# Norms of the removal keys ahead of the transposition, and prefix matrices spread by halves

### What does this kernel compute?

```python
removal_k = k * rem_mult
replacement_k = k * (1.0 + (iclr - 1.0) * iclr_mix)
kn = rmh / jnp.maximum(jnp.linalg.norm(rmh, axis=-1, keepdims=True), 1e-12)   # rmh: removal_k by heads
...
def step(wkv, x):
    d, a, knt, rk, vt, rt = x
    tmp = jnp.einsum('bhj,bhjk->bhk', a * knt, wkv)
    wkv = d[..., None] * wkv - knt[..., None] * tmp[:, :, None, :] + vt[..., None] * rk[:, :, None, :]
    return (wkv, jnp.einsum('bhij,bhj->bhi', wkv, rt))
...
def _L0_ffn_ref(x, ...):
    g = jnp.einsum('bsh,ehf->ebsf', x, w_gate)
    u = jnp.einsum('bsh,ehf->ebsf', x, w_up)
    expert_out = jnp.einsum('ebsf,efh->ebsh', silu(g) * u, w_down)
    out = jnp.einsum('ebsh,bse->bsh', expert_out, cw)
```

### What does the change do?

- Removal keys: VectorE makes them from the bank, in `kk` (two operations); GpSimd keeps their squares. TensorE sums the squares by heads (`norms`, two matmuls of 128x16); VectorE bounds, inverts and widens the sums; TensorE turns them back (two of 128x128); VectorE multiplies them into the keys in channel layout (`unit_keys`), ahead of `relay`.
- `relay` no longer transposes the squares. The first prefix step of a pass reads its keys from `lanes`; the copy in `keys_near` serves from the second step on.
- The two turns at the end of the prefix are separate. The prefix matrices are spread in four pieces, each for half of the chunks and half of the columns; VectorE copies piece 1, ScalarE the others. The first chain of links waits for pieces 0 and 1, the second for 2 and 3.
- `TIMES`, `LEAD` and `WARM` have new values, so the order on the engines differs; the fillers ahead of the first spread are 36 after prefix step (2, 2) in place of 5 that wait for nothing.

```diff
-BH, KH, VS, RK, SQ, END, RR = 0, STEPS, 2 * STEPS, 3 * STEPS, 4 * STEPS, 5 * STEPS, 5 * STEPS + 1
+BH, KH, VS, RK, END, RR = 0, STEPS, 2 * STEPS, 3 * STEPS, 4 * STEPS, 4 * STEPS + 1
 RELAY = RR + STEPS
+SQ = RELAY
...
-        ("mid_T", 0): (14, None), ("mid_T", 1): (25, None), ("gate", 0): (2, None), ("spread", 0): (5, None), ("blocks",): (59, None),
-        ("back",): (57, None), ("back_T",): (10, None), ("o_hid",): (4, None), ("o_out",): (1, None), ("ffn", 4): (8, None),
-        ("route", 4): (3, None)}
+        ("mid_T", 0): (11, None), ("mid_T", 1): (27, None), ("gate", 0): (2, None), ("spread", 0): (36, ("cut", 2, 2)),
+        ("blocks",): (60, None), ("back",): (56, None), ("back_T",): (5, None), ("o_hid",): (2, None), ("o_out",): (3, None),
+        ("ffn", 4): (12, None), ("route", 4): (3, None)}
...
-    op("dve", "turned", (0,), ("cut",) + END_OF_PREFIX, gathered_by(*END_OF_PREFIX))
+    op("dve", "turned", (0,), ("cut",) + END_OF_PREFIX, ("turned", 1))
+    op("dve", "turned", (3,), gathered_by(*END_OF_PREFIX))
+    op("dve", "turned", (2,), ("hop_copy", NC - 2))
...
-            op("dve", "link_mul", (u, c), ("chain_in", 3), ("link", u, c - 1) if c else ("chain_start",))
+            op("dve", "link_mul", (u, c), *(() if c else (piece_in(2 * u + 1), ("chain_in", 2 * u), ("turned", 3))), ("link", u, c - 1) if c else ("chain_start",))
...
+        def keys_of(k, n, first):
+
+            return (near if n else lambda slot: lane(PREFIX[k], slot))(first + STEPS - 1 - n)
+
+        def piece(n):
+
+            cs, js = slice(HALF * (n // 2), HALF * (n // 2 + 1)), slice(N // 2 * (n % 2), N // 2 * (n % 2 + 1))
+            return chain[:, cs, :, js].rearrange("p c i j -> p j i c")
...
                 pool.wait_ge(*done("kk", q))
-                if q - 1 == OWN_PASS:
-                    pool.wait_ge(*done("bonus_sum"))
-                step.inc(pool.tensor_tensor(rem[:], kk[:], col("rem").broadcast_to((P, TOK)), ALU.mult))
-                step.wait()
                 pool.tensor_tensor(field(SQ), steps(rem[:]), steps(rem[:]), ALU.mult).then_inc(S["remove"], 1)
...
+            def norms(q, back):
+
+                if not back:
+                    pe.wait_ge(*done("remove", q))
+                    take("norms", q)
+                else:
+                    pe.wait_ge(*done("key_norms", q))
+                dst = bank("norms", q)
+                for i in range(TILES):
+                    if back:
+                        ins = mm(tile(dst, i), tile(norms_wide, i), ident[:])
+                    else:
+                        ins = mm(dst[:, TOK + i * H:TOK + (i + 1) * H], tile(fields[:, SQ:SQ + STEPS, :].rearrange("p s c -> p (s c)"), i), head_sum[:])
+                ins.then_inc(S["norms"], 1)
...
-                mm(dst[:, 0:TOK], pick[:, 2 * n, :], fin_T)
-                mm(dst[:, TOK:2 * TOK], pick[:, 2 * n + 1, :], fin_T).then_inc(S["spread"], 1)
+                for j in range(N // 2):
+                    ins = mm(dst[:, P * j:P * (j + 1)], pick[:, N // 2 * (n % 2) + j, :], fin_T.rearrange("p (i c) -> p i c", c=NC)[:, :, HALF * (n // 2):HALF * (n // 2 + 1)])
+                ins.then_inc(S["spread"], 1)
...
+                    step.inc(dve.scalar_tensor_tensor(out=rem[:], in0=src, scalar=col("rem"), in1=here, op0=ALU.mult, op1=ALU.mult))
+                    ins = dve.tensor_tensor(kk[:], src, here, ALU.mult)
...
-                here = lanes[:, q % 2].rearrange("p s (h i) -> p (s h) i", h=HL)
-                dve.wait_ge(*done("relay", q))
-                step.inc(dve.tensor_reduce(key_sums[:], here[:, SQ * HL:(SQ + STEPS) * HL, :], AX_X, ALU.add))
-                step.wait()
-                step.inc(dve.tensor_scalar(key_sums[:], key_sums[:], 1e-24, None, ALU.max))
+                dve.wait_ge(*done("norms", q, 0))
+                step.inc(dve.tensor_scalar(key_sums[:], bank("norms", q)[:, TOK:TOK + TILES * H], 1e-24, None, ALU.max))
                 step.wait()
                 step.inc(dve.reciprocal(key_sums[:], key_sums[:]))
                 step.wait()
-                keys_here = here[:, KH * HL:(KH + STEPS) * HL, :]
-                dve.tensor_tensor(keys_here, keys_here, key_sums[:].unsqueeze(2).broadcast_to((P, STEPS * HL, N)), ALU.mult).then_inc(S["key_norms"], 1)
+                dve.wait_ge(*done("tok_kv", q))
+                dve.tensor_copy(norms_wide.rearrange("p (x j) -> p x j", j=N), key_sums[:].unsqueeze(2).broadcast_to((P, TILES * H, N))).then_inc(S["key_norms"], 1)
+
+            def unit_keys(q):
+
+                dve.wait_ge(*done("norms", q, 1))
+                dve.wait_ge(*done("kk", q))
+                dve.tensor_tensor(field(SQ), steps(bank("norms", q)[:, 0:TOK]), steps(rem[:]), ALU.mult).then_inc(S["unit_keys"], 1)
```

More of the change, by code:

```diff
@@ L91 @@
 W_AT = [12.0, 14.2, 16.4, 18.6, 20.8, 23.0, 25.2, 27.4]
-TIMES = {"expand": 2.3, "hop": 0.42, ("hop", NC - 1): 0.3, "unfold": 0.37 + FILL, "hop_copy": 0.28, ("hop_copy", NC - 1): 0.5, ("turned", 1): 0.73, ("turned", 2): 0.45, "late_blocks": 0.42, "stitch": 0.45, "stitch_copy": 0.28, ("link_mul", 1): 0.3, ("link", 1): 0.295, "keys_copy": 0.6, "hidden": 0.68, ("link_mul", 0): 0.235, ("link", 0): 0.23, "deposit": 0.72, "value_mul": 0.62,
+TIMES = {"piece_in": 0.95, ("turned", 0): 0.42, ("turned", 3): 0.68, "expand": 2.94, "hop": 0.46, ("hop", NC - 1): 0.3, "unfold": 0.42 + FILL, "hop_copy": 0.28, ("hop_copy", NC - 1): 0.5, ("turned", 1): 0.73, ("turned", 2): 0.62, ("blocks", 1): 0.42, "stitch": 0.45, "stitch_copy": 0.28, ("link_mul", 1): 0.3, ("link", 1): 0.295, "keys_copy": 0.6, "hidden": 0.68, ("link_mul", 0): 0.235, ("link", 0): 0.23, "deposit": 0.72, "value_mul": 0.73,
@@ L93 @@
          "carry_mul": 0.42, "deposit_mul": 0.62, "add": 0.605, "cut": 0.42, "cut_mul": 0.42, "add_pool": 0.72, "carry": 0.41, "value": 0.41,
          "decays": 1.7, "squash": 1.6, "chain_in": 1.09, "w_high": 1.05, "gelu_low": 0.98, "weigh": 0.62, ("change", 0): 0.42, "change": 0.86,
-         "added": 0.72, "summed": 1.02, "removed": 0.685, "exp": 0.46, "relay": 1.54, "key_norms": 1.47, "readout": 0.72, "combine": 1.19,
-         "remove": 1.31, "mix": 4.5, "outer": 0.62, ("scaled", 0): 0.45, "scaled": 0.68, "bh": 1.1, "through": 5.0, ("inner", 2): 1.11, "inner": 1.4,
+         "added": 0.72, "summed": 1.02, "removed": 0.74, "exp": 0.46, "relay": 1.25, ("norms", 0): 0.42, "norms": 0.42, "key_norms": 0.99, "unit_keys": 0.43, "readout": 0.72, "combine": 1.19,
@@ L105 @@
          ("r", 1): 0.84, ("r", 2): 1.05, "mid_T": 0.44, "mid_out": 1.06, "ffn_T": 0.44, "route": 0.49, "bias_sum": 1.5, "front_T": 0.44,
-         "hid_low": 1.03, "hid_kv": 1.03, "tok_low": 1.03, "tok_kv": 1.9, "hid_own": 1.03, "tok_own": 1.46, "bonus_sum": 0.7, "spread": 1.03,
+         "hid_low": 1.03, "hid_kv": 1.03, "tok_low": 1.03, "tok_kv": 1.9, "hid_own": 1.03, "tok_own": 1.46, "bonus_sum": 0.7, "spread": 1.05,
          "blocks_T": 0.3, "onto_own": 0.7, "back_turn": 0.44, "back_T": 0.44, "o_hid": 1.03, "o_out": 2.0}
@@ L130 @@
 NEAR = 0.1
-TWO_PORTS = {"restart", "link_mul", "removed", "scaled", "change", "fin", "key_norms", "bh", "kh", "rk", "mix",
+TWO_PORTS = {"restart", "link_mul", "removed", "scaled", "change", "fin", "bh", "kh", "rk", "mix",
              "in_norm", "ffn_norm", "front_norm", "inner", "scan", "w_low_dve", "y0", "through", "back_out", "gated", "bonus_mul"}
@@ L147 @@
 LOAD = 1.38
[L149 to L154, removed]
[3 rows of a table removed]
-        ("op", "silu", 25): 1431, ("op", "tok_low", 0): -1031, ("op", "tok_low", 2): -1002, ("op", "wo_copy"): -3997, ("prefix", 1): -1184,
-        ("restart", 1): 1911, ("rk", 2): -1653, ("silu", 1): -435, ("silu", 3): 308, ("tok_low", 2): -93, ("tokens", 1): -2786,
-        ("up", 4): -868, ("value", 1): 699, ("weigh", 1): 893}
+LEAD = {"bh": -1655, "bias_sum": 64, "bonus": 1329, "combine": -1575, "cut": 410, "decays": -2911, "deposit_mul": 17, "down": -2353,
+        "experts": -1992, "ffn_T": 2240, "ffn_norm": -1026, "ffn_rstd": -744, "front_norm": 1173, "hid_kv": 1878, "hid_low": 2313,
+        "hop_copy": 635, "kh": -780, "log": -33, "logits": -1210, "norms": -1219, "own_copy": 1347, "prefix": -155, "silu": -750,
+        "tok_kv": 300, "tok_low": 570, "up": 337, "value": -321, "vs": -455, "weights": -4443, "wo_copy": -1000, ("bh", 1): 1137,
+        ("bh", 3): 572, ("deposit", 0): -291, ("deposit_mul", 1): 2281, ("down", 1): -221, ("experts", 0): 1714, ("experts", 2): -1603,
+        ("experts", 3): -1088, ("ffn_norm", 3): 461, ("ffn_stats", 3): 477, ("front", 2): -3283, ("gate", 0): 318, ("hid_low", 3): -511,
+        ("hidden", 2): -1000, ("in_norm", 1): -1591, ("in_stats", 2): -2187, ("logits", 3): 333, ("mid_T", 1): 533, ("mid_out", 0): -1258,
+        ("mid_out", 2): -712, ("op", "add", 21): 441, ("op", "down", 15): 916, ("op", "down", 29): -548, ("op", "front_T", 2): -692,
[4 rows of a table added]
```

(56 more changed lines are left out.)

64 lines of the change are left out of this document (35 added, 29 removed), and 7 rows, old and new, of the table LEAD.

### What did one profiled run look like?

The page is one execution under the profiler, slowest core; times in us unless marked ns, Lnnn a source line. Parts: engine busy times, 40 slices in busy tenths (PEclk is TensorE's granted clock), DMA queues, the critical chain, the costliest instruction groups (busy, mean ns, idle before and its releaser), DMA issues. The chain is left out here.

```text
span 344.0 us, 6748 instructions; the slowest of 8 cores (341.0 to 344.0 us)
## 1 busy us (share of the span) xinstructions
PE 326.5 (95%) x2473; PEld 313.5 (91%) x2473; DVE 244.7 (71%) x630; ACT 153.0 (44%) x283; POOL 139.4 (41%) x199
## 2 busy tenths in 40 slices
PE   8898899999999999999999999979989999789996
PEld 8688799999999999999998999869989999589996
DVE  3688867444436999899999998968973978244433
ACT  0961326325579477953277534382114020352220
POOL 3296992000111376665343369976960000100000
PEclk9999899999999999999999999695558999999999
DMA  6995000000000000000000000000000000000000
GB/s 156 320 328 209 3 0 3 3 0 2 0 2 0 2 3 0 3 0 3 0 2 0 3 1 2 0 3 0 1 2 0 0 3 2 0 2 0 2 0 17
DMA packets 3776, 9.24 MB, mean 27 GB/s; under 512 B 672, under 2 KB 1312, under 8 KB 3616
## 3 DMA queue, kind: packets, MB, share of 16 engines
q1 hardware_dynamic: 3456, 8.54, 7.8%
q10 hardware_dynamic: 288, 0.28, 0.3%
HBM read 8.69 MB, written 0.13 MB: 26 GB/s over the span
## 5 line engine op out<-in xcount | busy, mean ns | idle before, releaser
L1258 PE MATMUL bank<-z_hi,w_lo 128*128 128x256 f32 x320 | 99.5, 311 | 0.7 <-DVE h_buf L1679 0.4
L1258 PE MATMUL bank<-z_lo,w_hi 128*128 128x256 f32 x320 | 90.5, 283 | 0.0
L1258 PE MATMUL bank<-z_hi,w_hi 128*128 128x256 f32 x320 | 90.3, 282 | 0.0
L1258 PE MATMUL bank<-w_down,h_buf 128*128 128x128 f32 x640 | 83.6, 275 | 0.0
L1110 ACT ACTIVATE s_buf<-bank 128x512 f32<-128x512 f32 x80 | 47.5, 598 | 81.0 <-PE bank L1258 80.3
L1679 DVE TENSOR_TENSOR h_buf<-s_buf,bank 128x512 f32<-128x512 f32 x80 | 54.6, 682 | 37.7 <-PE bank L1258 31.8
L1258 PEld LDWEIGHTS bank<-w_down,h_buf 128*128 128x128 f32 x640 | 77.7, 191 | 0.0
L1258 PEld LDWEIGHTS bank<-z_hi,w_lo 128*128 128x128 f32 x320 | 61.3, 192 | 1.7 <-issue 0.6
L1258 PEld LDWEIGHTS bank<-z_hi,w_hi 128*128 128x128 f32 x320 | 61.4, 192 | 0.3
L1258 PEld LDWEIGHTS bank<-z_lo,w_hi 128*128 128x128 f32 x320 | 60.8, 190 | 0.0
L1258 PE MATMUL bank<-ident 128*128 128x128 f32 x430 | 55.3, 290 | 1.6 <-POOL early L921 1.6
(11 more groups left out here) (239 smaller groups left out, 520.9 us busy)
## 6 DMA issues: line engine op xcount, KB each, us to landing
ring<-in_gate_up SPq DMA_DIRECT2D x4, 512.0 KB, 8.6
w_down<-in_down SPq DMA_DIRECT2D x8, 256.0 KB, 10.9
pack<-in_pack SPq DMA_DIRECT2D x1, 1164.5 KB, 17.8
lanes<-in_gate_up SPq DMA_DIRECT2D x2, 512.0 KB, 11.8
x<-in_x SPq DMA_DIRECT2D x4, 128.0 KB, 4.8
fields<-in_gate_up SPq DMA_DIRECT2D x1, 512.0 KB, 14.0
work<-in_gate_up SPq DMA_DIRECT2D x1, 512.0 KB, 15.8
keep<-in_mask SPq DMA_DIRECT2D x1, 384.0 KB, 18.0
```

Source lines behind the costliest of these rows:

```text
L1258: return pe.matmul(dst, lhs, rhs, start=start, stop=stop, **kw)
```

### How long did it take before?

| what | before |
|---|---|
| median of 3 runs | 345.84 us (344.93 to 346.11) |
| the profiled execution | 346.05 us |
| its span on the slowest core | 344.0 us |
| TensorE busy | 326.5 us (95%) |
| VectorE busy | 244.7 us (71%) |
| ScalarE busy | 153.0 us (44%) |
| GpSimd busy | 139.4 us (41%) |
| mean granted TensorE clock, by core | 0.940 to 0.950 |

### What was expected?

Bound by TensorE, busy nearly throughout until about 200 us, then from about 226 us by a VectorE chain; 2.3 + 0.3 + 4.8 + 1 - 2.3, about 6 us, taken as 5.3 for the clock: 340.5 us, 336.5 to 344.3.

### Faster or slower?

Run time went up by 3.7%.

The changed kernel took 359.08 us where 345.79 was measured for the kernel before beside it, a ratio of 1.0371 (95% interval 1.0339 to 1.0404). The prediction was 340.5 us, 336.5 to 344.3, with 0.11 for slower. Ratios here are to the kernel before on the same chip and leave disturbed executions out (one of the four of the changed kernel, at 377.33 us, stands in its median).

What follows compares the result with a forecast made beforehand.

Steps and rivals of the forecast that it cites:

- The first steps' keys come at once, 2.3 us, and a shorter transposition, 0.3 us: After the last pass's restart: first carry product no longer held, about 2.3 us gained; relay transposes fewer fields, 0.3 us less.
- The new work of the norms hides beside ScalarE's decays: On VectorE's chain ahead of the last relay: the new norm work should run beside ScalarE's decays, with no cost priced.
- the first two terms: In the last pass: 2.3 us from the first carry product's inputs being ready at once, 0.3 us from a shorter relay.
- From the end of the last prefix step to the first link 3.7 us in place of 8.5, with fillers holding the clock: Last cut to first link: turn 0.45, two spreads about 2.1, copy 1.1; 3.7 us, so 4.8 less.
- The early half's start gives 1 us more: Links after the prefix: the first half's links start ahead of the late ones, perhaps 1 us more gained.
- Added matmuls, 0.8 us a pass, 2.3 us: TensorE's full stretch: four small and four full matmuls per pass, about 0.8 us, cost 2.3 us over three passes.
- The way to a slower kernel: the 36 fillers behind late hops, held by 8 us or more, 350 us: Before the first spread: half clock until hops end near 253 us, fillers hold it 8 us or more; slower had 0.11.

### Why was the prediction wrong?

The forecast was 340.5 us, 5.3 faster; the kernel took 359.1, 12.8 us slower by the ratio (1.0371). The largest single cause is the 36 filler matmuls ahead of the first spread of the prefix matrices: with 5 in their place and all else kept the kernel took 352.8 us, so by the ratios they cost 6.3 of the 12.8. Of these, 5.1 us lie between the last prefix step and the join; the other 1.2 are a fall of TensorE's clock in the last expert pass that the slowest core escaped with 5 fillers. The 36 fillers wait for an early prefix step, but TensorE works in order, and it reached them only at 260.8, behind the hops (the chain of small matmuls over the own chunks), which ran at half clock from about 236 us on. They held TensorE until 270.3, while the matrices were ready at 263.2.

The second cause is the way of the key norms over VectorE, TensorE and VectorE in this order of work: with the norms put back into the lanes, behind the transposition as in the kernel before, and the fillers left in, the kernel took 354.2 us, 3.8 faster by the ratios. Part of it is a lock between VectorE and GpSimd: near 200 us the new copy that widens the norms took 2.30 us where it needs 0.29, beside GpSimd's expansions (products of 128x1024 for the hops, about 3 us each). TensorE waited 3.2 us for it and then ran at half clock to about 209 us. Moving the first two expansions behind that copy was worth 1.4 us (ratio 1.0330 for 1.0371, hardly clear of noise), and with the 5 fillers 8.2 us together (350.4 us).

The last 4.6 us stay open. With both edits the slowest core starts the last pass's scan of the decays 2.3 us later than in the kernel before, and from there to the transposition to the lanes it takes 11.3 us in place of 4.9; 4.3 us are won back behind it. Freeing the last pass's copy and turning its norms back one hop earlier cut the 11.3 to 9.0 us and gained no time (350.5 us), as the next expansion then held the restart. With the norms in the lanes the stretch is still 8.8 us. So the new planned order is the suspect for the rest, and no run put the old order back.

Point by point:

- *The first steps' keys come at once, 2.3 us, and a shorter transposition, 0.3 us.* Right in size, near enough. The first product of the prefix steps follows the restart at once instead of 2.4 us later, but takes 0.73 us for 0.42, and the transposition takes 1.27 us for 1.55.
- *The new work of the norms hides beside ScalarE's decays.* This step failed. From the last scan to the transposition it is 10.9 us in place of 4.9. The norms' turn back was ready for TensorE at 239.6 us, stood behind hops at half clock until 241.9, and VectorE waited 2.4 us for it. The norms were put on an engine with an ordered queue, inside the chain that sets the end. In the last pass this ate what the first two terms gave: with the norms put back into the lanes it was 2.1 us less ahead of the transposition and 2.0 more behind it. The rest of the 6.0 us was there without the new way of the norms too.
- *From the end of the last prefix step to the first link 3.7 us in place of 8.5, with fillers holding the clock.* This step failed most. It took 10.8 us. The fillers did bring the clock back (1.00 from 264 us on), and the spread took 3.7 us instead of 5.7, but it started 7.0 us later for it. With 5 fillers the gap is 5.5 us: the rest of the idea was right and sized 1.8 us too well, as the spread then runs at half clock (3.8 us from its start to VectorE's copy, where two spreads were put at 2.1).
- *The early half's start gives 1 us more.* It gives nothing: VectorE's order puts one product of the late half behind the first of the early one, so the early half stands until the late one is in. From the late half's first product to the join it is 14.3 us, against 13.9 before. The halves and the split turn alone, put into the kernel before, won 2.1 us up to the join and 1.0 us of time (345.0 us, ratio 0.9971).
- *Added matmuls, 0.8 us a pass, 2.3 us.* The size held for the matmuls themselves: in the first two passes, at full clock, they kept TensorE for 0.84 and 0.73 us. It held by luck. Both prices, 0.14 and 0.25 us, count one of the two records that each matmul has, and the 0.25 stands in a stretch with a granted clock of 0.50, not at full clock; the slips nearly cancel. What failed is the step from their length to the delay: the statistics of the last pass start 5.3 us later on the slowest core (5.6 by the medians). Moving the expansions took 2.0 of the 5.6 back and putting the norms back into the lanes 1.5. Even if the two add up, 2.1 us are neither, and they stay open with the order of work.
- *The way to a slower kernel: the 36 fillers behind late hops, held by 8 us or more, 350 us.* This was the mechanism, at 7.1 us in the trace. The fault was to give slower only 0.11. The rows of the kernel before spoke for it: the hops stood at half clock until 253 us, and nothing in the change made them faster. Started from the clock those rows show, 31 more fillers behind the hops could only be late. It also let the norms cost no more than the length of their matmuls, which is part of why even its 350 us was 9 us short.

The Trainium skill, "SBUF — State Buffer", section "SBUF: two separate sides", says that VectorE and GpSimd share a pair of ports under an exclusive lock. It names a VectorE operation in a two-port mode, or one with two inputs in SBUF against a GpSimd operation that reads SBUF; whichever of the two starts first keeps the pair for its whole instruction, and the other is blocked. The traces agree in part. The copy ended with GpSimd's expansion (203.5 and 203.3 us) and fell from 2.30 to 0.29 us when the expansion was moved; small reductions and operations on PSUM beside one were not held. But some products with two inputs in SBUF were not held either. In the kernel before, under an expansion:

```profile
218.05 2.87 POOL L1018 TENSOR_TENSOR early<-work,head_ones 128x1024 f32<-128x1024 f32 x1
...
219.89 0.42 DVE L1830 TENSOR_TENSOR onward<-onward,cut_prod 128x256 f32<-128x256 f32 x1
```

What sets the held ones apart was not tried. By that rule the new copy, made SBUF to SBUF beside operations of 3 us, was open to a stall of up to one of them, and the prediction priced none.

### What carries over to other kernels?

A filler in an engine's ordered queue has two dates: when its wait is met, and when the engine gets there. Count it from the second, at the clock that the old trace shows for the work ahead of it, and ask what it delays if that work ends late. A short VectorE operation moved next to a long one on GpSimd can take the long one's time, and each time the long one was moved here another operation was held, so look at everything on the chain within its length. Starting half of two interleaved chains early brought nothing here, as their order alternates from the first step. And compare the same core, or medians of the cores: the slowest core of one profile is not the slowest of the next.

### What did the runs show of the hardware?

- The lock has many victims. Under GpSimd's expansions, products of 128x1024 that take about 2.9 us, these VectorE operations took far more than usual: a scan 2.37 for 0.75 us, a copy 2.30 and 2.85 for 0.29, products of two SBUF inputs 2.76 and 1.85 for 0.42, a restart 1.54 for 0.41. Three of them (the product of 2.76, the copy of 2.85, the restart) appeared only when an operation before had been freed. Products with two SBUF inputs that took their usual 0.42 us under an expansion stand in the traces too.
- TensorE's row says busy in full, 15.00 of 15.00 us, from 245 to 260 us in the changed kernel in the hops, and the granted clock is 0.50, the lower level of 1.2 GHz; in the fillers, which run from 260.8, it is 1.00 (2.4 GHz) from 264 on. Both rows are full, so the row of busy time doesn't tell the clock: read the granted clock beside it.
- A gain of 2.1 us before the last expert pass arrived as 1.0: with the halves alone in the kernel before, the clock was granted at 0.50 from 302 to 304 us, where the kernel before had 1.00. TensorE had been busy 0.82 of 2.00 us from 298 to 300 us there; the kernel before had a hole of the like, 0.68 of 2.00 us, from 300 to 302, and kept its clock.
- The same hole can cost the clock on one core and not on the next. In one execution of the changed kernel TensorE was busy 0.31 of 2.00 us from 302 to 304 us on cores 0 and 2 alike; then core 0 was granted 1.00 throughout and core 2 0.56 from 306 to 308. The drop is worth about 1.2 us at the end (67.8 to 68.0 us from the join to the end where it fell, 66.7 to 66.8 where not). Why the one falls and the other not was not tried.
